# Gate scores from the rows before their second norm, and GpSimd's weight splits moved behind the gate

**Profile.** One profiled execution on the slowest core, in us unless ns is written; L12 is line 12 of the kernel. 1 busy time (PEld: TensorE's weight loads), 2 busy tenths in 40 slices (PEclk: granted clock), 3 DMA queues, 4 the chain that ended last, 5 costly groups with the idle time before them and its releaser, 6 DMA issues.

```text
span 409.3 us, 5804 instructions; the slowest of 8 cores (398.6 to 409.3 us)
## 1 busy us (share of the span) xinstructions
PE 332.4 (81%) x2011; PEld 268.1 (66%) x2011; DVE 325.7 (80%) x587; ACT 253.3 (62%) x456; POOL 183.3 (45%) x146
## 2 busy tenths in 40 slices
PE   0499999299995588999314999889798989988994
PEld 0485998289894477846104887768577767766773
DVE  3698699999999999996996657497767968768843
ACT  1287266677765898871424356676777766767730
POOL 1443044500000002230593249678778777886840
PEclk9989999779999899978755799999999999999999
DMA  7937200000000038500654318999999999999901
GB/s 193 300 125 54 40 2 0 0 14 14 14 27 3 15 90 220 165 0 15 212 168 145 116 61 262 290 269 275 289 294 285 267 293 291 264 310 279 303 16 58
DMA packets 18644, 61.81 MB, mean 151 GB/s; under 512 B 4257, under 2 KB 6321, under 8 KB 18610
## 3 DMA queue, kind: packets, MB, share of 16 engines
q1 hardware_dynamic: 16498, 60.86, 49.7%
q0 software_dynamic: 2112, 0.52, 2.0%
HBM read 62.41 MB, written 0.54 MB: 154 GB/s over the span
## 4 chain that ended last, share of the span: by engine, by line
DVE 37%; DMA 23%; PE 18%; POOL 9%; issue 8%; ACT 4%; SPq 0%; DVEq 0%; ACTq 0%
DMA w_raw<-ffn_w 21%; POOL dn_lo L974 9%; DVE mask L522 6%; DVE mask L527 5%; DVE uvf L497 5%; DVE uvr L507 3%; DVE uvf L496 3%; PE bank L1425 3%; DVE uv L514 2%; DMA xall<-x 2%; PE bank L1173 2%; PE bank L1174 2%; PE bank L1175 2%; ACT dn_hi L1033 2%; PE bank L1251 2%
## 5 line engine op out<-in xcount | busy, mean ns | idle before, releaser
L974 POOL TENSOR_TENSOR dn_lo<-w_raw,dn_hi 128x512 fp32r<-128x512 f32 x64 | 134.4, 2110 | 58.4 <-ACT dn_hi L1033 58.0
L585 DVE TENSOR_TENSOR up_lo<-w_raw,up_hi 128x1024 fp32r<-128x1024 f32 x60 | 82.8, 1387 | 39.9 <-ACT dn_hi L1033 39.6
L1032 ACT CAST up_hi<-w_raw 128x1024 fp32r<-128x1024 f32 x64 | 67.4, 1053 | 41.7 <-DMA w_raw<-ffn_w 41.2
L1220 PE MATMUL bank<-uv,mask 128*128 128x198 bf16 x512 | 56.8, 259 | 20.0 <-DVE mask L527 11.1
L1016 ACT ACTIVATE mask<-s_bc,s_big 128x256 fp8e5<-128x256 f32 x160 | 67.2, 497 | 3.2 <-PE bank L1220 2.4
L1220 PEld LDWEIGHTS bank<-uv,mask 128*128 128x128 fp8e5 x512 | 47.0, 101 | 33.1 <-DVE sums L534 11.4
L1173 PE MATMUL bank<-up_hi,Xe_hi 128*128 128x512 f32 x128 | 52.0, 407 | 8.1 <-DVE up_lo L585 8.0
L1175 PE MATMUL bank<-up_hi,Xe_lo 128*128 128x512 f32 x128 | 50.8, 397 | 0.0
L1174 PE MATMUL bank<-up_lo,Xe_hi 128*128 128x512 f32 x128 | 50.7, 396 | 0.0
L955 POOL TENSOR_TENSOR av<-av,sums 128x264 f32<-128x264 f32 x2 | 1.5, 742 | 86.3 <-DVE sums L534 86.3
L1033 ACT CAST dn_hi<-w_raw 128x512 fp32r<-128x512 f32 x64 | 39.7, 620 | 0.0
(11 more groups left out here) (179 smaller groups left out, 685.1 us busy)
## 6 DMA issues: line engine op xcount, KB each, us to landing
w_raw<-ffn_w SPq DMA_DIRECT2D x64, 768.0 KB, 6.7
xall<-x SPq DMA_DIRECT2D x3, 1024.0 KB, 15.3
s_bc<-s_rows SPq DMA_DIRECT2D x16, 128.0 KB, 3.9
xall<-x SPq DMA_DIRECT2D x2, 512.0 KB, 5.7
w_seqT<-W_seqT SPq DMA_DIRECT2D x1, 1024.0 KB, 12.2
w_seq<-W_seq SPq DMA_DIRECT2D x1, 1024.0 KB, 17.9
w_out<-W_out SPq DMA_DIRECT2D x1, 1024.0 KB
adj<-adjT POOLq DMA_DIRECT2D x4, 128.0 KB, 5.2
```

The costliest lines, as they stand in the source:

```text
L585: nc.vector.tensor_tensor(ul, raw_at(u)[:, 0:WUP], uh.bitcast(F32), ALU.subtract).then_inc(up_lo_ok, 1)
L974: nc.gpsimd.tensor_tensor(dl, raw_at(u)[:, WUP:], dh.bitcast(F32), ALU.subtract).then_inc(dn_lo_ok, 1)
L1032: nc.scalar.copy(uh, raw_at(u)[:, 0:WUP])
L1220: last = mm(bank[h % 2][:, t * PARTS * Q2:(t + 1) * PARTS * Q2], mask[:, n % RING, k, t * P:(t + 1) * P], uv[:, j, h, :], start=(j == 0 an ...
```

**Starting point.**

| what | before |
|---|---|
| time, median of 3 runs | 408.23 us (404.72 to 410.8) |
| profiled execution, its own time | 411.06 us |
| span of the profiled core (slowest of 8) | 409.3 us (the cores: 398.6 to 409.3) |
| busy: TensorE / VectorE / ScalarE / GpSimd | 81% / 80% / 62% / 45% |
| chain that ended last, by engine | VectorE 37%, DMA 23%, TensorE 18%, GpSimd 9% |
| largest line of that chain | `w_raw<-ffn_w` 21% (weight loads) |
| DMA | 61.81 MB, mean 151 GB/s |

**Task.**

```python
x = x + gnn(layernorm(x), adj)            # x2 below: 2048 x 512, f32
xn = layernorm(x)                         # (x - mean) / sqrt(var + 1e-5)
scores = xn @ Wg.T                        # 8 experts
topk_scores, topk_idx = top_k(scores, 2)
gating = sum(one_hot(topk_idx) * softmax(topk_scores)[..., None], axis=-2)
hidden = silu(xn @ W1[e].T) * (xn @ W2[e].T)      # 1024 wide, for each expert e
x = x + sum_e gating[:, e] * (hidden @ W3[e].T)
```

**Change tried.**

- The gate scores are computed from x2 itself, transposed (`x2T`), with gate weights `wg_c` from which each expert's mean over the 512 inputs is taken away. The difference of the two best scores is multiplied by the row's 1/sigma (`rs[:, 3]`) before the softmax. The column sums for `wg_c` come from four matmuls with ones in `degrees`.
- The transposes of `xn` are made only in the branch for crowded experts.
- VectorE runs `select` ahead of `xn_lows`; `xn_hi` is made in two halves.
- GpSimd's list: units 0 and 1 stand beside the two tiles of x2, each ahead of that tile's power; units 2 and up wait for the crowd test (`PLACED`). Its up parts are units 5, 6, 7 (before: 2, 3, 4, 5). VectorE's up splits of units 2, 3, 4 stand after the crowd test, after `Xe_low(0)` and after `make_gates`.
- ScalarE splits units 0 to 2 before the last two `keep_hidT`, unit 3 after `xn_hi`, 4 between the two `Xe_high`, and 5 to 7 after them.

```diff
-ON_POOL = (2, 3, 4, 5)
+ON_POOL = (5, 6, 7)
...
+                nc.vector.scalar_tensor_tensor(wg_c[:], bank[4][:, R:R + E].unsqueeze(1).broadcast_to([P, KT, E]), -1.0 / D,
+                                               wg[:], ALU.mult, ALU.add).then_inc(wg_ok, 1)
...
+                gstep(nc.vector.tensor_tensor(top[:, 2, :], top[:, 2, :], rs[:, 3, :], ALU.mult))
...
             for k in range(RT):
                 second_norm(k)
+            select()
             xn_lows()
-            select()
             take_places()
             one_hot(0)
             one_hot(1)
             look_for_crowd()
-            split_lo(6)
+            split_lo(2)
             Xe_low(0)
+            split_lo(3)
             Xe_low(1)
             make_gates()
-            split_lo(7)
+            split_lo(4)
...
-            for u in range(3):
-                split_lo(u)
-
             pool.wait_ge(hidT_raw, NG)
...
             for k in range(RT):
+                pool.wait_ge(x2_ok, X2_ALL * k + 1)
+                split_lo(k)
                 pool.wait_ge(x2_ok, X2_ALL * (k + 1))
                 nc.gpsimd.tensor_tensor(rs[:, 1, k:k + 1], rs[:, 0, k:k + 1], minus_half[:, 0:1], ALU.pow).then_inc(rs_ok, 1)
-            for u in range(3, UN):
+            pool.wait_ge(gate_dve, PLACED)
+            for u in range(RT, UN):
                 split_lo(u)
...
-            for u in range(2):
+            for u in range(3):
                 split_hi(u)
             keep_hidT(NG - 2)
-            split_hi(2)
             keep_hidT(NG - 1)
...
-            for u in range(3, 6):
-                split_hi(u)
             for k in range(RT):
-                act.wait_ge(XT_raw, k + 1)
-                nc.scalar.copy(xnT[:, :, k * P:(k + 1) * P],
-                               bank[4 + k][:].rearrange("p (k i) -> p k i", k=KT)).then_inc(xnT_ok, 1)
-            nc.scalar.copy(xn_hi[:], xn[:]).then_inc(xn_hi_ok, 1)
-            split_hi(6)
+                act.wait_ge(x2T_raw, k + 1)
+                nc.scalar.copy(x2T[:, :, k * P:(k + 1) * P],
+                               bank[4 + k][:].rearrange("p (k i) -> p k i", k=KT)).then_inc(x2T_ok, 1)
+            for k in range(RT):
+                act.wait_ge(xn_ok, XN_ALL * (k + 1))
+                nc.scalar.copy(xn_hi[:, k, :], xn[:, k, :]).then_inc(xn_hi_ok, 1)
+            split_hi(3)
             act.wait_ge(gate_dve, GATE_EXP)
             nc.scalar.activation(top[:, 2, :], top[:, 2, :], ACT.Exp).then_inc(gate_exp, 1)
-            split_hi(7)
             Xe_high(0)
+            split_hi(4)
             Xe_high(1)
+            for u in range(5, AHEAD):
+                split_hi(u)
...
+            pe.wait_ge(x2_ok, 2)
+            turn_rows(0, acc, x2T_raw)
+            pe.wait_ge(wg_ok, 1)
+            gate_scores(0)
+            pe.wait_ge(x2_ok, X2_ALL + 2)
+            turn_rows(1, acc, x2T_raw)
+            gate_scores(1)
             count_places()
```

More of the change, by code:

```diff
@@ L101, in build @@
         wg = keep("wg", [P, KT, E], F32)
+        wg_c = keep("wg_c", [P, KT, E], F32)
         minus_half = keep("minus_half", [P, QT], F32)
@@ L157, in build @@
         rs = keep("rs", [P, 4, RT], F32, S)
-        XH = keep("XH", [P, KT, R], F32R, S)
-        XL = keep("XL", [P, KT, R], F32R, S)
         act_s = keep("act_s", [P, 2, R], F32, S)
@@ L177, in build @@
         ohT = keep("ohT", [PLACES, OHT_RING, R], F32R, S)
+        U = ExitStack()
+        x2T = keep("x2T", [P, KT, R], F32, U)
+        XH = keep("XH", [P, KT, R], F32R, U)
+        XL = keep("XL", [P, KT, R], F32R, U)
+        U.close()
         Xe_hi = keep("Xe_hi", [P, 2, KT, EPG, PLACES], F32R, S)
@@ L282, in build @@
         XT_raw = sem("XT_raw")
-        xnT_ok = sem("xnT_ok")
+        x2T_raw = sem("x2T_raw")
+        x2T_ok = sem("x2T_ok")
+        wg_ok = sem("wg_ok")
         xn_hi_ok = sem("xn_hi_ok")
@@ L322, in build @@
         SEL = 13
-        GATE_EXP = 15
-        PLACED = 18
+        GATE_EXP = 16
+        PLACED = 19
         V32 = lambda ap: ap.bitcast(I32)
@@ L395, in down_bank @@
             return bank[(4, 7)[e % 2]]
-        xnT = ez[:].rearrange("p t d -> p (t d)").rearrange("p (k i) -> p k i", k=KT)
         SU, SU_VAR = [0], [0] * NQ
@@ L618, in X_lows @@
                     o = slice(k * P, (k + 1) * P)
-                    nc.vector.tensor_tensor(XL[:, :, o], xnT[:, :, o], XH[:, :, o].bitcast(F32), ALU.subtract).then_inc(XL_ok, 1)
+                    nc.vector.tensor_tensor(XL[:, :, o], bank[4 + k][:].rearrange("p (k i) -> p k i", k=KT),
+                                            XH[:, :, o].bitcast(F32), ALU.subtract).then_inc(XL_ok, 1)
             G = [0]
@@ L673, in xn_lows @@
             def xn_lows():
-                dve.wait_ge(xn_hi_ok, 1)
+                dve.wait_ge(xn_hi_ok, RT)
                 nc.vector.tensor_tensor(xn_lo[:], xn[:], xn_hi[:].bitcast(F32), ALU.subtract).then_inc(xn_lo_ok, 1)
@@ L1073, in all_rows @@
                 for k in range(RT):
-                    o = slice(k * P, (k + 1) * P)
-                    nc.scalar.copy(XH[:, :, o], xnT[:, :, o]).then_inc(XH_ok, 1)
+                    act.wait_ge(XT_raw, k + 1)
+                    nc.scalar.copy(XH[:, :, k * P:(k + 1) * P],
+                                   bank[4 + k][:].rearrange("p (k i) -> p k i", k=KT)).then_inc(XH_ok, 1)
                 for u in range(UN):
@@ L1207, in degrees @@
                 for j in range(NT):
-                    last = mm(bank[4][:, 0:R], ones_bf[:], adj[:, j, :], start=(j == 0), stop=(j == NT - 1))
+                    mm(bank[4][:, 0:R], ones_bf[:], adj[:, j, :], start=(j == 0), stop=(j == NT - 1))
+                pe.wait_ge(wg_in, 16)
+                for k in range(KT):
+                    last = mm(bank[4][:, R:R + E], ones[:], wg[:, k, :], start=(k == 0), stop=(k == KT - 1))
                 last.then_inc(deg_ready, 1)
@@ L1261, in gate_scores @@
             def gate_scores(t):
-                pe.wait_ge(xnT_ok, t + 1)
+                pe.wait_ge(x2T_ok, t + 1)
                 for k in range(KT):
-                    last = mm(bank[6][:, t * E:(t + 1) * E], xnT[:, k, t * P:(t + 1) * P], wg[:, k, :],
+                    last = mm(bank[6][:, t * E:(t + 1) * E], x2T[:, k, t * P:(t + 1) * P], wg_c[:, k, :],
                               start=(k == 0), stop=(k == KT - 1))
@@ L1376, in all_rows @@
             def all_rows():
+                pe.wait_ge(Xe_lo_ok, 2)
+                for k in range(RT):
+                    turn_rows(k, xn, XT_raw)
                 pe.wait_ge(XL_ok, RT)
@@ L1468, in _, with turn_rows @@
             project_out(3)
-            for k in range(RT):
-                pe.wait_ge(xn_ok, XN_ALL * (k + 1))
+            def turn_rows(k, rows, raw):
                 for q in range(KT):
[L1473 to L1477, removed]
+                    last = nc.tensor.transpose(bank[4 + k][:, q * P:(q + 1) * P], rows[:, k, q * P:(q + 1) * P], ident[:])
+                last.then_inc(raw, 1)
+            pe.wait_ge(x2_ok, 2)
[5 more added lines that the diff above has]
+            gate_scores(1)
             count_places()
```

**Estimate beforehand.** Bound by the weight stream from 246 to 391 us (DMA engines 93% busy, 280 GB/s). Unit 8's split 8 us sooner, less up to 3 us for an emptier ring: 408.2 minus about 7.5 gives 400.5 us, range 394 to 408.

**Outcome.** Faster: a run takes 0.85% less time than it did.

The changed kernel takes 404.53 us (median of 20 runs, 401.72 to 408.0) against 408.32 us (20 runs, 404.72 to 419.6): a ratio of 0.9915, 95% interval 0.9893 to 0.9937, so 0.85% or about 3.5 us faster. The profiled execution took 403.93 us; its slowest core spans 402.2 us. The ratios leave out slow runs, as one of 425.09 us in which one die was granted a clock of 0.79 to 0.81 and the other 0.93 to 0.94; the medians hold all runs.

A forecast was written before the change was run, and what follows sets the result against it.

The forecast's parts named there:

- What sets the end: Weight stream after 246 us: the end follows when it runs unbroken, so how much sooner the third pair comes counts.
- The gate chain: Scores wait for x2, not xn: both norms about 3 us instead of 10, gather from 225.34 to about 215.
- What is given back: Between gather and unit 8's split: of ten us sooner, 8 arrive, with that split at about 232.
- The backlog and the first SiLU: After the crowd test GpSimd's splits take 15 to 21 us; ScalarE waits for units 6 and 7 until about 226.
- the slower case of 412 us: GpSimd's backlog starves third and fourth pair; unit 8's split no earlier, ring emptier: about 412 us; no separate chance given.
- An emptier ring: Ring of four raw weight slots: one unit less already landed at unit 8's split, costing back up to 3 us.

**Why the prediction was half right.**

The forecast was 400.5 us, about 7.5 us less than before; 404.5 us was measured, 3.5 to 3.8 us less. The direction and the frame were right, but the gain came out at about half, and most of that came from a place that the forecast did not name.

- **What sets the end: right.** The forecast said that the end hangs on when the third pair of weight units has its SiLU, because only then unit 8 is split and the weight stream goes on. Over five kernels the third SiLU, counted from the last head's sums at the end of the attention, came 2.3 to 7.7 us sooner than before and the time fell by 2.6 to 6.5 us. With unit 4's split put ahead of the gate operations, the loads restarted 9.5 us earlier while the third pair stayed where it was, and the kernel took 405.3 us.
- **The gate chain: right, and larger than said.** It said that both norms would cost 3 us instead of 10 and the gather come ten us sooner. The norms went from 10.5 us (205.15 to 215.69) to 2.2 us (204.44 to 206.62), and the gather from 225.34 to 212.65 us.
- **What is given back: the step that failed.** The forecast said that eight of the ten us would arrive at unit 8's split, and charged GpSimd's held-back splits only with slots that come free late and with pairs that wait for them. It put at nothing what they do to VectorE, though it had just used that effect for the norms. It let 6 us pass from the first SiLU (226) to unit 8's split (232), where the kernel before took 6.5 us (233.03 to 239.58); the changed kernel took 12.6 us (224.64 to 237.28). The contention did not go away, it moved: GpSimd now makes its upper splits from 218.8 us on beside VectorE's gate operations (small ones that turn scores into weights), unit 4's split and four one-hots, all in front of the first product (VectorE's multiplication of the first pair's SiLU by the other up-projection). That stretch took 3.4 us before (230.36 to 233.74) and 13.3 us in the changed kernel (218.00 to 231.30). These 9.9 us more are the main cause of the small outcome.
- **How much of it counted.** Part of the 9.9 us would have been spent in any case, as the first SiLU ended only at 225.0 us; from there to 231.3 VectorE alone held the product, 6.3 us. For the third pair TensorE needs the bank that this product frees, and it stood idle 8.47 us before 231.76; before, it went from the gather to the third SiLU without a stop. Medians of the 8 cores say the same. Counted from the first operation of x2, the first SiLU came 6.1 us sooner (26.6 for 32.7), but the third stood 11.0 us behind the first instead of 6.0, and so came only 1.4 us sooner (37.3 for 38.7). With only the gates made after the fifth product the third SiLU followed the first by 6.8 us, and the kernel took 401.5 us. With GpSimd's three upper splits given to VectorE, which then had more to do there, it followed by 8.1 us, the first product came 2.7 us sooner after the gather, and the time was 402.8 us.
- **The backlog and the first SiLU: right.** GpSimd's held-back splits were put at 15 to 21 us; they took about 17 (212.84 to 230.53 us) and did not starve the third pair, as the slower case of 412 us had it. The first SiLU was expected to be held until 226 us by units 6 and 7 landing late; it came at 224.64. But its product then waited 6.7 us for VectorE.
- **An emptier ring, up to 3 us (the sum took half a microsecond): did not show.** From unit 8's rounding to the last unit's took 146.6 us before and 144.5 us after (medians of 8 cores).
- **A gain that was not counted.** The new place of GpSimd's split of unit 2 leaves the last head's division alone (0.23 us for 2.05), and x2 comes 2.8 us sooner after the last sums. The old kernel with that one split moved took 406.3 us against 409.1 beside it, a ratio of 0.9937 (0.9914 to 0.9961): most of the measured 0.9915, with intervals that overlap. If the two gains add, which was not tried, the shorter gate chain alone gave about one microsecond (an estimate). So the direction came out right mostly by a gain that was not forecast, which is luck.

On VectorE's long operations: the Trainium skill, page "SBUF — State Buffer", section "Who interferes with whom", states that a VectorE instruction with two SBUF inputs contends with a GpSimd instruction that reads SBUF, that the port pair which the two engines share is an exclusive lock, and that the order of issue decides who blocks. This trace agrees: an operation on 2 elements a partition took 2.36 us beside a GpSimd split of 2.41 us, and both ended within 0.05 us of each other, while an addition with one of its two inputs in PSUM took 0.69 us beside a GpSimd split of 1.27 us.

What stays open: what an earlier landing of units 6 and 7 would give. With the gates out of the way the first product followed the first SiLU within 0.7 us on five of the 8 cores (0.8 us in the kernel before, median). What is left there is thus mostly the first SiLU, for which ScalarE waits until these units have landed. On the slowest core the one-hots (ended at 227.33 us) and the first SiLU (ended at 227.51) were done almost together, and they were not tried apart. It was also not tried whether the DMA or the engines set the pace after unit 8.

**What to carry to other kernels.**

When a change makes one engine quiet in a stretch, its work goes somewhere: list the other engine's operations that it will now run beside, and price them by the same contended rows that gave the gain. Then carry every shift on to the event that the end really follows (here the third SiLU), for an intermediate stage that comes sooner is worth nothing by itself: here 12 us at the gather were 1.4 us at the third SiLU. Small operations that are needed late, such as the gates, don't belong in front of the operation that the critical path waits for.

**What the runs showed of the hardware that was not expected.**

- A blocked VectorE operation shows as busy, not as waiting: the profile gives 2.36 us to an operation on 2 elements a partition (0.16 us in the kernel before), and the chain of waits puts it down to VectorE. Of a busy share of 8.73 in 8.80 us (222.9 to 231.7) more than half was waiting: the same operations take about 3.4 us uncontended, an estimate from rows of 0.18, 0.18, 1.22, 1.11 and 0.74 us.
- The wait had a second price on TensorE. Its granted clock was 1.00 (2.4 GHz) from 219 to 222.9 us; then it had nothing to do until the first product, which VectorE began at 231.3. From 231.7 to 235.5 us the granted clock was 0.50 (1.2 GHz), and the chain shows eight matmuls of the third pair at 0.35 to 0.43 us instead of 0.23, about 1.5 us on the way to the third SiLU (an estimate from these rows). Both kernels ran their gather at 0.50 (225 to 229 us before, 212.6 to 214.7 in the changed kernel), but in the kernel before the granted clock was 1.00 from 231.4 us to the third SiLU at 239.
